# A fused attention and mixture-of-experts layer: reordered transposes, gate interleaving and staged expert-weight loads

## The diff under test

Four things are changed. In phase 2, the deferred transposes of an earlier tile are emitted between `f_att` and `f_z` of the present tile, no longer behind its `f_z`; since the program's dependency record has one entry for all of `attB`, this also changes which `f_z` a transpose waits for (before, the one of the present tile, now the one before it), and `f_z` now waits for that transpose. Expert loads are emitted in stages A to D with a semaphore each, and a matmul waits for its own expert's stage: A (experts 0, 1, as before), B (2, 3, ahead of the stores of `xres`), C (5, 6, 7, behind them), D (4). The loads of `eb_s` and `sel8` are emitted ahead of the gate. In the gate loop the last chunk's four layer-norm transposes come behind gate tiles 2, 5, 8, 11, where they came behind 0 to 3.

```diff
-                self.emit_expert_load(e, b)
+                self.emit_expert_load(e, b, stage="A")
...
                 self.on("tensor", f_att)
+
+                while len(self._p2_pend) > 1:
+                    for engn, fn in self._p2_pend.pop(0):
+                        self.on(engn, fn)
+                if self._ln2_pend:
+                    for engn, fn in self._ln2_pend.pop(0):
+                        self.on(engn, fn)
...
                 self._p2_pend.append(ttpend)
-                while len(self._p2_pend) > 2:
-                    for engn, fn in self._p2_pend.pop(0):
-                        self.on(engn, fn)
-                if self._ln2_pend:
-                    for engn, fn in self._ln2_pend.pop(0):
-                        self.on(engn, fn)
...
+        for e in range(self.n_in_c2):
+            if e not in self._we_loaded and \
+                    not _win_overlaps(e, ["kv_s", "q_s", "attB", "kvaug"]):
+                self.emit_expert_load(e, b, stage="B")
+
         self._x2_dumped = {}
 
         def f_dump(eng):
...
         self.on("sync", f_dump)
 
+        for e in range(self.n_in_c2):
+            if e not in self._we_loaded and not _win_overlaps(e, ["kv_s"]):
+                self.emit_expert_load(e, b, stage="C")
         for e in range(self.n_in_c2, E):
-            self.emit_expert_load(e, b)
+            self.emit_expert_load(e, b, stage="C")
+
+        self.bind_we_aliases()
+        self.merge_region("attA", "scoresT")
+        self.merge_region("attA", "eb_s")
+
+        def f_eb(eng):
...
+        self.on("gpsimd", f_eb)
...
-            if self._ln2_pend:
+            if self._ln2_pend and t % 3 == 2:
...
-        self.on("gpsimd", f_eb)
+        while self._ln2_pend:
+            for engn, fn in self._ln2_pend.pop(0):
+                self.on(engn, fn)
 
         for e in range(E):
             if e not in self._we_loaded:
-                self.emit_expert_load(e, b)
-        wetot = k.cnt("s_we")
-        for e in range(E):
-            k.note_w(f"we{e}", "s_we", wetot)
-            if b > 0:
-                k.note_w(f"we{e}", "s_wes", k.cnt("s_wes"))
+                self.emit_expert_load(e, b, stage="D")
+        self.flush_we_notes()
```

More of the change, by code:

```diff
@@ L277, in build @@
         pbt = [nc.alloc_psum_tensor(f"pbt{i}", [128, 1024], BF16) for i in range(2)]
-        semnames = (["s_pe", "s_v", "s_sc", "s_c", "s_wl", "s_we", "s_st",
-                     "s_ac0", "s_ac1", "s_scr", "s_scrk", "s_wls", "s_wes",
+        semnames = (["s_pe", "s_v", "s_sc", "s_c", "s_wl", "s_st",
+                     "s_ac0", "s_ac1", "s_scr", "s_scrk", "s_wls",
                      "s_eb"]
+                    + [f"s_we{st}" for st in "ABCD"]
+                    + [f"s_ws{st}" for st in "ABCD"]
                     + [f"s_x{ch}" for ch in range(NCH)]
@@ L423, in emit_wkv_reload, with emit_expert_load @@
         self.on("sync", f)
-    def emit_expert_load(self, e, b):
+    def emit_expert_load(self, e, b, stage="D"):
         k = self
@@ L430, in emit_expert_load @@
         if b == 0:
+            sem = f"s_we{stage}"
             def f(eng):
@@ L435, in f @@
                 k.wait(eng, "gpsimd", "s_scr", self._scr_total)
-                k.inc(eng.dma_start(
+                i = k.inc(eng.dma_start(
                     k.we[e].ap().rearrange("p (t n) -> p t n", t=DT),
                     k.dr["ew"][e].rearrange("(t p) n -> p t n", p=128)),
-                    "s_we", 16)
+                    sem, 16)
+                self._we_pend.append((e, sem))
             self.on("gpsimd", f)
         else:
+            sem = f"s_ws{stage}"
             def f(eng):
@@ L446, in f, with flush_we_notes @@
                 k.wait(eng, "sync", "s_scr", self._scr_total)
-                k.inc(eng.dma_start(
-                    k.we[e].ap(), k.dr[f"scr_we{e}"]), "s_wes", 16)
+                i = k.inc(eng.dma_start(
+                    k.we[e].ap(), k.dr[f"scr_we{e}"]), sem, 16)
+                self._we_pend.append((e, sem))
             self.on("sync", f)
+    def flush_we_notes(self):
+        for e, sem in self._we_pend:
+            self.note_w(f"we{e}", sem, self.cnt(sem))
+        self._we_pend = []
     def emit_scratch_w_qkv(self):
@@ L472, in f @@
         def f(eng):
-            k.wait(eng, "scalar", "s_we", k.cnt("s_we"))
+            for st in "ABCD":
+                k.wait(eng, "scalar", f"s_we{st}", k.cnt(f"s_we{st}"))
             for e in range(self.cfg["E"]):
@@ L1133, in emit_batch, with _win_overlaps @@
             cut_dump(); return
+        sb = {nm: (rlo, rhi) for nm, rlo, rhi in self._suite_bounds()}
+        def _win_overlaps(e, names):
+            lo, hi = e * ewsz, (e + 1) * ewsz
+            return any(sb[nm][0] < hi and lo < sb[nm][1] for nm in names)
+        for e in range(self.n_in_c2):
+            if e not in self._we_loaded and \
+                    not _win_overlaps(e, ["kv_s", "q_s", "attB", "kvaug"]):
+                self.emit_expert_load(e, b, stage="B")
         self._x2_dumped = {}
@@ L1148, in emit_batch @@
         self.on("sync", f_dump)
+        for e in range(self.n_in_c2):
+            if e not in self._we_loaded and not _win_overlaps(e, ["kv_s"]):
+                self.emit_expert_load(e, b, stage="C")
         for e in range(self.n_in_c2, E):
-            self.emit_expert_load(e, b)
+            self.emit_expert_load(e, b, stage="C")
[3 more added lines that the diff above has]
+        def f_eb(eng):
+            k.wait_rw(eng, "gpsimd", "eb_s")
+            self.deps_w["eb_s"] = {}
+            self.deps_r.pop("eb_s", None)
+            k.inc(eng.dma_start(k.eb_s.ap(), k.dr["eb"]), "s_eb", 16)
+            k.wait_rw(eng, "gpsimd", "sel8")
+            self.deps_w["sel8"] = {}
+            self.deps_r.pop("sel8", None)
+            i = k.inc(eng.dma_start(k.sel8.ap(), k.dr["sel8"]), "s_eb", 16)
+            k.note_w("eb_s", "s_eb", i)
+            k.note_w("sel8", "s_eb", i)
+        self.on("gpsimd", f_eb)
         self.merge_region("ktmp0", "gate")
@@ L1528, in f @@
         def f(eng):
-            for s in ["s_ac0", "s_ac1", "s_we", "s_wl", "s_st", "s_eb"]:
+            for s in (["s_ac0", "s_ac1", "s_wl", "s_st", "s_eb"]
+                      + [f"s_we{st}" for st in "ABCD"]
+                      + [f"s_ws{st}" for st in "ABCD"]):
                 if k.cnt(s):
```

## The computation

```python
x = L0_attn_x                       # (32, 2048, 1024) f32
h = _layernorm(x)
qkv = h @ W_qkv.T ; q, k = exp(-0.5*q*q), exp(-0.5*k*k)
kv = einsum('bhnd,bhne->bhde', k, v); k_sum = k.sum(axis=2)
z = 1.0 / (einsum('bhnd,bhd->bhn', q, k_sum) + 1e-06)
att = einsum('bhnd,bhde,bhn->bhne', q, kv, z)
x = x + att @ W_proj.T + b_proj
h = _layernorm(x)
logits = einsum('bsd,ed->bse', h, gate_w) + gate_b
gate_score = softmax(keep the top 2 of 8 logits, the others -inf)
expert_out = einsum('bsd,edo->bseo', h, expert_w) + expert_b
out = x + einsum('bseo,bse->bso', expert_out, gate_score)
```

## Where the time went without the edit

| | before |
|---|---|
| time, median of 3 | 3742.58 us |
| the profiled execution's own time | 3743.79 us |
| its span, slowest core (cores 3705.6 to 3742.2) | 3742.2 us |
| TensorE busy | 3164.6 us (85%) |
| VectorE busy | 1073.7 us (29%) |
| ScalarE busy | 666.5 us (18%) |
| TensorE share of the chain that ended last | 76% |
| VectorE / DMA / ScalarE share of that chain | 6% / 5% / 3% |
| HBM read, written | 159.76 MB, 92.27 MB |

### One profiled run, no edit

How to read it: one execution, slowest core, us unless ns; L and a number is a source line. 1 busy time by engine, 2 the same in 40 slices (tenths; PEclk the granted TensorE clock), 3 DMA queues, 4 the chain that set the end, 5 groups by cost and what they waited for, 6 DMA issues and landing times.

```text
span 3742.2 us, 44678 instructions; the slowest of 8 cores (3705.6 to 3742.2 us)
## 1 busy us (share of the span) xinstructions
PE 3164.6 (85%) x18304; PEld 1522.1 (41%) x18304; DVE 1073.7 (29%) x1436; ACT 666.5 (18%) x1097; POOL 135.5 (4%) x166
## 2 busy tenths in 40 slices
PE   4987659999588777999949877899994988699998
PEld 2444324444244433444424443344442444344443
DVE  3223412222231442222222244222222333422221
ACT  2433200000143430000015343000002443200000
POOL 0000000000000000000000000000000000000000
PEclk9878779999798888999979987899997998699999
DMA  9061492111501113111160103211115011411111
GB/s 181 1 158 40 82 247 38 18 23 17 161 31 47 45 65 122 23 18 18 17 191 1 64 27 108 85 18 17 23 17 186 1 68 46 158 17 18 18 17 23
DMA packets 74200, 229.60 MB, mean 61 GB/s; under 512 B 9298, under 2 KB 25682, under 8 KB 68754
## 3 DMA queue, kind: packets, MB, share of 16 engines
q0 software_dynamic: 37664, 58.94, 11.3%
q1 hardware_dynamic: 33890, 130.06, 9.7%
q10 hardware_dynamic: 2448, 37.75, 3.0%
HBM read 159.76 MB, written 92.27 MB: 67 GB/s over the span
## 4 chain that ended last, share of the span: by engine, by line
PE 76%; DVE 6%; DMA 5%; SPq 4%; issue 4%; ACT 3%; another core or an unknown queue 1%; DVEq 0%; ACTq 0%; POOL 0%; POOLq 0%
PE pb L127 74%; SPq L127 4%; PE pbt L127 2%; DMA we<-scr_we 2%; DVE attB L127 2%; ACT ktmp L127 2%; DVE st L127 1%; DMA wkv_s<-wkvT 1%; DMA wkv_s<-scr_wkv 1%; DVE r_all L127 1%; ACT attA L127 1%; DMA sel<-sel 1%; DVE lnx L127 0%; DVE kv_s L127 0%
## 5 line engine op out<-in xcount | busy, mean ns | idle before, releaser
L127 PE MATMUL pb<-we,lhsT_lo 128*128 128x512 bf16 x4096 | 902.5, 381 | 72.2 <-DMA we<-ew 46.5
L127 PE MATMUL pb<-we,lhsT_hi 128*128 128x512 bf16 x4096 | 894.5, 379 | 0.0
L127 PEld LDWEIGHTS pb<-we,lhsT_lo 128*128 128x128 bf16 x4096 | 397.3, 98 | 575.0 <-issue 110.9
L127 PEld LDWEIGHTS pb<-we,lhsT_hi 128*128 128x128 bf16 x4096 | 400.8, 98 | 483.3
L127 PE MATMUL pb<-wkv_s,lnx 128*128 128x512 bf16 x2048 | 488.2, 403 | 61.0 <-DMA wkv_s<-scr_wkv 39.9
L127 ACT ACTIVATE q_s<-xres 128x1024 bf16<-128x1024 f32 x128 | 135.2, 1057 | 1885.5 <-DMA xres<-x 1566.3
L127 DVE TENSOR_TENSOR lhsT_hi<-lnx,z 128x4096 bf16<-128x4096 bf16 x64 | 146.7, 2292 | 691.6 <-PE pb L127 691.6
L127 DVE TENSOR_TENSOR lhsT_lo<-lnx,z 128x4096 bf16<-128x4096 bf16 x64 | 146.7, 2293 | 690.0 <-PE pb L127 689.6
L127 PEld LDWEIGHTS pb<-wkv_s,lnx 128*128 128x128 bf16 x2048 | 207.7, 102 | 334.5 <-issue 153.8
L127 PE MATMUL pb<-wp_s,attA 128*128 128x512 bf16 x1024 | 262.3, 402 | 0.0
L127 PE MATMUL pb<-lnx,wq_s 128*128 128x512 bf16 x1024 | 230.5, 385 | 10.0 <-ACT ktmp L127 9.3
(11 more groups left out here) (72 smaller groups left out, 1543.0 us busy)
## 6 DMA issues: line engine op xcount, KB each, us to landing
we<-scr_we SPq DMA_DIRECT2D x24, 2048.0 KB, 18.3
xres<-x SPq DMA_DIRECT2D x16, 2048.0 KB, 26.6
out<-xres SPq DMA_DIRECT2D x64, 512.0 KB, 2.6
out<-otmp POOLq DMA_DIRECT2D x128, 256.0 KB, 5.0
we<-ew POOLq DMA_DIRECT2D x8, 2048.0 KB, 38.3
scr_we<-we ACTq DMA_DIRECT2D x8, 2048.0 KB, 27.1
wkv_s<-scr_wkv SPq DMA_DIRECT2D x12, 1024.0 KB, 22.0
wq_s<-scr_wq ACTq DMA_DIRECT2D x3, 2048.0 KB, 12.8
```

The source lines that it names most:

```text
L127: last = getattr(eng, name)(*a, **kw)
```

## Timing with the edit

Run time went down by 1.9%.

| | before | after |
|---|---|---|
| time, median of 10 runs each | 3745.22 us | 3674.86 us |
| ratio, 95% interval | 1 | 0.9809 [0.9786, 0.9831] |
| the profiled execution's own time | 3743.79 us | 3667.3 us |
| its span, slowest core | 3742.2 us | 3665.8 us |

The kernel became 1.9% faster, 70 us between the medians.

What follows compares the result with a forecast made beforehand. The prediction took TensorE's waits in three stretches per batch (attention, the way into the experts, the gate) as what the change touches: 3743 - 60 - 30 + 10 = 3663 us; it predicted 3662 us, range 3620 to 3712.

Steps and rivals of the forecast that it cites:

- attention: Phase 2 attention chunks: transposes waiting for the normalisation before save about 15 us per batch, 60 in all.
- batch 0: Way into batch 0's experts: early expert 2 load and matmuls gated by stage start experts near 485, saving 30 us.
- batches 1 to 3: Last projection to first expert matmul: stores behind a load, experts start after 47 us; cost 3 us each, 10 in all.
- over 2% faster: Outcome class for the whole kernel's time, given a chance of 0.52.
- way to a slower kernel: Stores at half rate add 28 us in three batches, transposes give nothing: near 3805 us; chance of slower 0.04.
- behind three loads: Batch 0: the selector lands behind three more or less serial loads, 12.4 us per load, near 480.
- The semaphores: Batches 1 to 3, before the experts: per-stage waits remove TensorE's 8 to 10 us wait for loads.
- The gate loop: Gate's new order, claimed to be worth about 1 us per batch.
- stores at half the rate: Stores behind the last projection run at half of 301 GB/s, adding 28 us in each of three batches.

## Review

### Why the prediction was right, and where its terms were off

The forecast was 3662 us, faster, in a range of 3620 to 3712; the kernel took 3674.86 us. Its sum was -60 for attention, -30 for batch 0, +10 for batches 1 to 3; core 7 shows -66, -24 and +19. The direction and the mechanism held. The forecast gave "over 2% faster" a little more than half; 1.9% with an interval of 1.7 to 2.1% leaves that open.

**The main cause.** The kernel became faster because the `attB` transposes in phase 2 no longer wait for the present tile's normalisation. With that move alone the kernel before came to 0.982 of its time [0.978, 0.986], the same as the whole change (0.981); with everything else of the change but not that move it came to 0.9976. TensorE's wait for `attB` fell from 83.3 to 13.1 us, or to 25.9 with the 12.8 us that the profile puts down to the instruction behind the multiply (`r_all`).

The forecast took this for a matter of time alone. In the kernel before, the transposes of tile m-2 came behind the multiply that overwrites their half of `attB`, so they read tile m's values; the move also gives each tile its own.

**Attention (forecast 15 us per batch, measured 17.0 in batch 1, 16.4 over four).** The pieces laid out anew by hand gave 15 us for a later chunk and 12.5 for the first; the trace has 14.2 to 15.1 and 12.2. The layout had the transposes wait one normalisation less, with ScalarE's copies out of PSUM (1.02 us each) between them. The forecast's way to a slower kernel, 3805 us, had the transposes hold up the next normalisation until the gain was gone: VectorE does wait for them, but 14.3 us in 30 waits over the whole run, 0.9 at most.

**Batch 0 (forecast 30 us, measured 24).** The forecast had the selector land 50 us after the last projection, "behind three loads" of 12.4 us each, which is 37 us, and did not say what the rest was. Both the price and the count were off. The 12.4 was half of the selector's own 24.7 us before, but the two loads ahead of it had been issued 6.9 us earlier. GpSimd's queue in batch 0 of the kernel before, then after (last column: how long GpSimd had waited, and for whom):

```profile
434.08 1.76 POOL L127 DMA_DIRECT2D we<-ew  x2 [208.09 <-DVE st L127]
440.95 0.54 POOL L127 DMA_DIRECT2D sel<-sel  x1 [4.61 <-DVE kv_s L127]
```

```profile
411.12 0.87 POOL L127 DMA_DIRECT2D we<-ew  x1 [32.90 <-PE pb L127]
413.34 0.87 POOL L127 DMA_DIRECT2D we<-ew  x1 [1.35 <-ACT q_s L127]
415.75 1.75 POOL L127 DMA_DIRECT2D we<-ew  x2 [1.53 <-DMA out<-xres]
421.74 0.53 POOL L127 DMA_DIRECT2D sel<-sel  x1 [3.74 <-DVE kv_s L127]
```

Before, the selector landed at 465.7, 31.6 us after the first of two loads, 16 us for each. After, four loads stand ahead of it (experts 3, 5, 6, 7), and the selector, 16 KB, lands 45.7 us after its issue, 57 us after the projection: some 14 us for each of the four 4 MB f32 reads. That the forecast still came within 7 us of the landing is luck in part, as its 50 us hold four loads of 12.4. The Trainium skill, page "DMA: Bandwidth & Descriptors", section "Two DMAs through the same engine are not ordered", says that descriptors of one queue start in order on each engine; this trace agrees, with 45.7 us for a transfer that takes 8.9 us in batch 1, where the loads are on another queue.

**Batches 1 to 3 (forecast +3 us each, measured +5.7 in batch 1, +19 in all).** The step was right: SyncE issues in order, its wait for expert 3's space now stands ahead of the sixteen stores, the selector's space waits for the stores, and the experts wait for the selector. With the loads of experts 2 and 3 put behind the stores again the stretch from last projection to first expert matmul fell from 49.6 to 37.7 us and the kernel by 35 us, to 0.9715 of the time before. The stores ended 35.3 us after the last projection, as forecast (35), but by two errors that cancel: 11.7 MB were moved in that time, not 10.5, at 335 GB/s and not 301. The selector took 8.9 us, and from the end of the stores to the first expert matmul it was 14 us in all, where the forecast had 12.

**The semaphores.** The forecast had them remove the 8 to 10 us wait for loads per batch, and they do: with all experts made to wait for all loads again the changed kernel lost 35 us.

**The gate loop (forecast about 1 us saved per batch, not put into the sum): wrong in sign.** The forecast gave no reason for its 1 us. Gate tiles 0 to 2 now come ahead of the first layer-norm transpose, but there are two PSUM banks for them, and gate tile 2 needs the copy of tile 0, which VectorE makes only behind its four layer-norm multiplies. TensorE's waits on the way into the experts of batch 1, before and then after:

```profile
PE pbt L127 <- DVE kv_s L127: 8.6, 1, 8.6
...
PE pb L127 <- DVE lgraw L127: 1.8, 1, 1.8
```

```profile
PE pb L127 <- DMA sel<-sel: 11.8, 1, 11.8
PE pb L127 <- DVE lgraw L127: 11.7, 1, 11.7
```

The wait for the first transpose's source turned into a longer one for the gate's copy, and the first two transposes are no longer done beside VectorE's work. With the stores put first, where the gate ends this stretch, it lasts 23.3 us from the last update of `xres` (1309.54) to the last gate copy (1332.85), against 21.4 before (1391.91 to 1413.32): 1.9 us more. In the kernel as changed this is hidden behind the selector, so it costs nothing there. No run put the gate loop back by itself, so this rests on the traces.

**The other half of that slower way, stores at half the rate,** did not come either: in the 35 us behind the last projection the core moved 11.73 MB, 335 GB/s. The Trainium skill, page "DMA: Bandwidth & Descriptors", section "Measured (HBM→SBUF, 128 partitions, SWDGE, issued from GpSimd)", gives about 358 GB/s to each of two cores that share an HBM domain and both stream; the trace is 6% under that, with stores in the mix.

### What to carry to other kernels

With in-order engines and one dependency record per buffer, the place at which a deferred step is emitted sets what it waits for: emit it ahead of the next step that writes the buffer, and lay out two or three tiles by hand to see what it gives. The same layout shows whether the deferred step still reads what it should: here, emitted behind the write, it waited longer and read another tile's values. A record for each half of the buffer should shorten the wait further, as a transpose now still waits for the other half's multiply; no run tried it.

Before putting a load ahead of stores on one queue, ask what the load's own wait holds back; a wait for one 2 MB buffer held back 8 MB of stores that in the kernel before, and with the stores put first, had nearly all gone out during phase 2. And when loads get semaphores of their own, look for the small transfer (here 16 KB) that becomes the last one.

### What the runs showed of the hardware that was not expected

A 16 KB transfer took 45.7 us behind four casting loads (f32 in HBM to bf16 on the core) on GpSimd's queue, and 8.9 us behind none on that queue, while 2 MB loads ran on SyncE's. Loads and stores mixed in one stretch ran at 335 GB/s with the DMA engines busy throughout; the stretch before, mostly loads, had 323 GB/s at 93% busy from its first load on (1396.7 to 1435.8), so the mix was not slow. TensorE's granted clock in the attention stretches of batch 1 stayed between its levels of 1.2 and 2.4 GHz, 0.61 to 0.65 of full speed against 0.59 to 0.63 before, though their idle time fell by a third to a half; in the expert stretch behind them it was 0.99 both times.
